# A two-layer perceiver block: the last stage by tiles, its first tile woven into the latent attention before it

## The chip, the cores and the metric

The kernel runs on one core of a Trainium2 chip, in one launch. What counts is the device time of one execution in microseconds; the profile gives one such execution instruction by instruction. Engines are named as in the profile: PE (TensorE matmul), PEld (its weight loads), DVE (VectorE), ACT (ScalarE), POOL (GpSimd), SP (SyncE, which here issues all DMAs).

## The reference

An input `x` of 4 x 64 rows of 256 passes six residual blocks, each on a layer norm of `x`. The first five are a cross attention over 1,024 context rows, a self attention, a mixture of experts, a second cross attention and a self attention over a latent of 64 columns. The sixth, in which the change lies, is the sum of a dense and a sparse ("mosa") attention with eight heads of 64 each:

```python
def _mosa_branch(X, router_w, wqkv, wo):
    scores = jnp.einsum('bth,hn->bnt', X, router_w)
    _, idx = jax.lax.top_k(scores, k)              # k = 64 // 8 = 8 rows for each head
    gates = jax.nn.sigmoid(jnp.take_along_axis(scores, idx, axis=-1))
    Xg = jnp.take_along_axis(X[:, None], idx[..., None], axis=2)
    Q, K, V = jnp.split(jnp.einsum('bnkh,hnd->bnkd', Xg, wqkv), 3, axis=-1)
    Q, K = _rope(Q, pos, 32, 10000.0), _rope(K, pos, 32, 10000.0)
    att = jnp.where(causal, Q @ K.T / 8, -jnp.inf)
    AV = softmax(att) @ V * gates                  # put back at the rows idx
    return out @ wo
def _dense_branch(X, wqkv, wo):                    # the same for all 64 rows, without router and gates
    ...
x = x + _mosa_branch(norm(x), ...) + _dense_branch(norm(x), ...)
```

## The kernel before

The 256 rows are two tiles of 128 (t = 0, 1), each with two batches of 64. Every engine has one program, written out by hand and run in order; engines meet in semaphores only. A bank is one eighth of PSUM, 512 fp32 columns. The sparse branch is computed on all rows: what the router didn't select gets a penalty of -1e30 ahead of the softmax.

Three stages matter here. The second cross attention runs over eight pairs of heads (`PAIRS_C`); into its later pairs the first tile of the latent attention (stage 4, names with `e_`) is woven already. Behind it come the last rows of its output projection (L1122 to L1129), then the latent attention's second tile by itself: norm, `e_queries_keys(1)`, two `e_scores(1, u)`, values, softmax on DVE and ACT, `e_transposes`, `e_values`, `e_out(1)` (L1130 to L1144). Only then comes the last stage (`f_`), both tiles together in each step: the norm's transposes, the router (`f_rt`), projections of queries and keys for both branches (`L1154` to L1162), rotations on DVE, transposes (`f_transposes`), values, scores, softmax, output projection. `keep_clock(n, bank)` issues n matmuls whose result nobody reads (L505 PE MATMUL ps<-cst, bf16).

Matrix products that need more than one rounded part are split: `mm_split` adds high x high, low x high and high x low, six matmuls for a contraction of 256, in the type fp32r. The high parts of the query and key weights are copied by ACT (`wqk_high_part`), the low parts subtracted by POOL (`wqk_low_part`); those of the value weights likewise (L1572, L498). A product in plain fp32 shows as two instructions in the profile.

In the last stage's softmax DVE first scales the scores and adds the causal mask (L2105), then takes the maxima (`less_max`), ACT takes the exponentials, DVE normalises. For an index in `WIDE` the maxima are subtracted and the sums taken by DVE, and ACT does one instruction of 512 columns in place of eight of 64. The selection's penalty reaches PSUM by one fp32 matmul from `negp`, which DVE has spread over four pairs of heads (L2069).

On DVE these lines stand between the selection and the first rotation:

```python
for r in range(PAIR8):
    nc.vector.tensor_scalar(negp[:, :, r, :], neg8.rearrange("p (t k) -> p t k", t=TT), const("pairpick")[0:E, r:r + 1], None, ALU.mult)
dve.wait_ge(f_e, 1)
link(nc.vector.tensor_scalar_add(gate8, gate8, 1.0))
link(nc.vector.reciprocal(gate8, gate8))
nc.vector.tensor_tensor(gate8, gate8, sel8, ALU.mult).then_inc(f_neg, 1)
...
rotate(0)
```

## Time and profile before

| what | us |
|---|---|
| timed runs | 457.05, 462.57, 465.12; median 462.57 |
| profiled execution, whole | 457.5 |
| its span, first to last instruction | 455.7 |
| mean granted TensorE clock | 0.992 of full speed |
| PE busy | 413.2 |
| DVE busy | 242.3 |
| ACT busy | 212.2 |
| POOL busy | 86.3 |

The span runs from the first instruction to the last; the 1.8 us around it belong to the execution's time but to no instruction. Times of single instructions are counted from the span's start. Busy times of different engines overlap. Fillers count as busy.

### The profile page before, as it was taken

How to read it: one execution, taken by the hardware profiler on the slowest of the kernel's cores; microseconds unless marked ns; L12 is line 12 of the kernel's file. 1: busy time of each engine (PE TensorE's matmuls, PEld its weight loads, DVE VectorE, ACT ScalarE, POOL GpSimd, SP SyncE). 2: the span in 40 equal slices, each digit the busy share in tenths (PEclk: the TensorE clock that was granted, in tenths of full speed). 3: DMA queues.
4: the chain of work that ended last, by engine and by line, in shares of the span. 5: the costliest groups of instructions: out<-in, count | busy, mean ns of one | idle time of the engine just before them, and what ended most of it. 6: DMA issues, size and time to landing. Idle time of an engine off the chain costs nothing.

```text
span 455.7 us, 8339 instructions
## 1 busy us (share of the span) xinstructions
PE 413.2 (91%) x3405; PEld 314.0 (69%) x3405; DVE 242.3 (53%) x482; ACT 212.2 (47%) x481; POOL 86.3 (19%) x79
## 2 busy tenths in 40 slices
PE   7699999999998988899889899999999996888997
PEld 4487787787876564454467778888987784456756
DVE  5666564665546386332365642363464533777571
ACT  2456475474554362112224645563647741334561
POOL 2140210400000302000041934009002551031000
PEclk9999999999999999899999999999999999989999
DMA  8502009100002798114393200200700013000000
GB/s 243 199 1 93 2 5 427 56 1 0 1 4 94 280 431 304 60 23 175 109 381 163 95 0 1 93 0 1 276 2 1 0 24 163 0 2 1 1 1 24
DMA packets 6682, 42.63 MB, mean 94 GB/s; under 512 B 817, under 2 KB 1457, under 8 KB 3826
## 3 DMA queue, kind: packets, MB, share of 16 engines
q1 hardware_dynamic: 6642, 42.06, 24.2%
q8 instruction: 29, 0.48, 0.4%
q14 instruction: 11, 0.09, 0.1%
HBM read 41.80 MB, written 0.26 MB: 92 GB/s over the span
## 4 chain that ended last, share of the span: by engine, by line
PE 68%; DVE 21%; ACT 6%; issue 3%; POOL 1%; DMA 1%; DVEq 0%; ACTq 0%
PE ps L505 59%; PE ps L641 3%; DVE work L1693 3%; PE ps L947 2%; DVE nmax L1935 2%; DVE ctxN L1700 2%; DVE arena L2069 1%; ACT wide L1361 1%; ACT work L1444 1%; DVE keyS L1645 1%; DVE probT L1693 1%; PE ps L1171 1%; DVE probT_low L1645 1%; DVE stats L1629 1%; ACT probT_high L1258 1%
## 5 line engine op out<-in xcount | busy, mean ns | idle before, releaser
L440 POOL TENSOR_TENSOR ctxT_parts<-wide,ctxT_parts 128x512 fp32r<-128x512 f32 x24 | 32.1, 1378 | 98.1 <-DVE ctxT_parts L1650 98.1
L1693 DVE CUSTOM_DVE_ANT_0 work<-ps,fside 128x1024 f32<-128x1024 f32 x24 | 29.3, 1222 | 37.4 <-PE ps L505 37.4
L1258 ACT ACTIVATE ctxN<-ps 128x512 f32<-128x512 f32 (+1 forms) x37 | 22.2, 599 | 50.7 <-PE ps L641 42.4
L505 PE MATMUL ps<-ctxT_parts,qp_high 128*128 128x512 f32 x128 | 38.2, 401 | 0.0
L1935 DVE TENSOR_REDUCE nmax<-ps 128x1 f32<-128x1024 f32 x16 | 19.5, 1220 | 31.7 <-PE ps L505 31.7
L505 PE MATMUL ps<-cst 128*128 128x512 bf16 (+1 forms) x126 | 34.3, 405 | 0.0
L505 PE MATMUL ps<-probT_high,natural 128*128 128x256 f32 x256 | 33.1, 286 | 0.9 <-ACT probT_high L1258 0.9
L505 PEld LDWEIGHTS ps<-probT_high,natural 128*128 128x128 f32 x256 | 31.2, 191 | 3.8 <-issue 3.8
L1258 ACT ACTIVATE arena<-ps 128x512 f32<-128x512 f32 (+2 forms) x31 | 17.9, 577 | 27.7 <-PE ps L505 27.7
L1295 ACT ACTIVATE work<-work,nmax 128x1024 f32<-128x1024 f32 x24 | 27.6, 1151 | 2.7 <-DVE nmax L1693 2.4
L505 PE MATMUL ps<-ctxT_parts,wkv_high 128*128 128x512 f32 x64 | 21.6, 419 | 7.1 <-DVE keyS L1645 4.8
L1645 DVE TENSOR_TENSOR probT_low<-ps,probT_high 128x512 fp32r<-128x512 f32 x32 | 20.5, 682 | 13.1 <-ACT probT_high L1258 13.1
L641 PE MATMUL ps<-cst,work 128*128 128x128 f32 x192 | 25.8, 277 | 1.3 <-DVE ctxN L1700 1.3
L423 POOL TENSOR_TENSOR rstd<-vareps,cst 128x1 f32<-128x1 f32 x12 | 6.9, 577 | 104.7 <-DVE vareps L1631 104.6
L505 PE MATMUL ps<-keyS,qop 32*128 32x512 f32 x192 | 26.5, 406 | 0.0
L505 PEld LDWEIGHTS ps<-ctxT_parts,qp_high 128*128 128x128 f32 x128 | 23.2, 188 | 4.8
L641 PEld LDWEIGHTS ps<-cst,work 128*128 128x128 f32 x192 | 21.0, 141 | 8.0 <-issue 7.6
L1258 ACT ACTIVATE probT_high<-ps 128x512 fp32r<-128x512 f32 x32 | 17.3, 594 | 16.3 <-PE ps L947 16.3
L505 PE MATMUL ps<-wkv_high,ctxT_parts 128*128 128x256 f32 x128 | 21.7, 292 | 2.4 <-DVE keyS L1645 2.2
L1700 DVE COPY ctxN<-ps 128x512 f32<-128x512 f32 x32 | 22.0, 686 | 3.2 <-PE ps L641 2.7
L1444 ACT ACTIVATE work<-ps,nmax 128x1024 f32<-128x1024 f32 x16 | 17.8, 1114 | 10.7 <-DVE nmax L1935 10.7
L1258 ACT ACTIVATE xnT<-ps 128x256 f32<-128x256 f32 x12 | 4.6, 384 | 36.9 <-PE ps L532 36.9
(250 smaller groups left out, 873.2 us busy)
## 6 DMA issues: line engine op xcount, KB each, us to landing
ring<-in_experts SPq DMA_DIRECT2D x3, 2176.0 KB, 10.8
wide<-in_experts SPq DMA_DIRECT2D x3, 2176.0 KB, 17.2
wide<-in_ctxT SPq DMA_DIRECT2D x6, 1024.0 KB, 5.1
arena<-in_experts SPq DMA_DIRECT2D x2, 2176.0 KB, 10.1
ring<-in_ctxN SPq DMA_DIRECT2D x3, 1024.0 KB, 8.9
wide<-in_ctxT SPq DMA_DIRECT2D x4, 512.0 KB, 6.1
wide<-in_w_f SPq DMA_DIRECT2D x1, 2048.0 KB, 8.1
ring<-in_w_f SPq DMA_DIRECT2D x1, 2048.0 KB, 7.3
```

The costliest lines, as they stand in the source:

```text
L423: nc.gpsimd.tensor_tensor(rstd[:, t:t + 1], vareps[:, t:t + 1], const("mhalf")[:, 0:1], ALU.pow).then_inc(rstd_ready, 1)
L440: ins = nc.gpsimd.tensor_tensor(ctxT_parts[:, b % 2, 0, c, at], ctxT[:, b % 2, 0, c, at], ctxT_parts[:, b % 2, 1, c, at].bitcast(F32), ALU ...
L505: return nc.tensor.matmul(out, lhsT, rhs, start=start, stop=stop, **kw)
L641: last = nc.tensor.transpose(bank(4 + n // 4)[:, n % 4 * P:(n % 4 + 1) * P], work_a[u % 4][:, n * P:(n + 1) * P], ident)
L947: last = nc.tensor.transpose(bank(4 + n // 4)[:, n % 4 * P:(n % 4 + 1) * P], work[:, u % 3, n * P:(n + 1) * P], ident)
L1258: return nc.scalar.activation(out, in_, ACT.Copy, **kw)
L1295: nc.scalar.activation(work_a[u % 4], work_a[u % 4], ACT.Exp, bias=nmax[:, u:u + 1], scale=-1.0, accum_out=rsum[:, u:u + 1]).then_inc(exp_ ...
L1444: nc.scalar.activation(work[:, u % 3, :], banks(2 * (u % 2), 2), ACT.Exp, bias=nmax[:, u:u + 1], accum_out=rsum[:, u:u + 1]).then_inc(c_p, 1)
L1645: return nc.vector.tensor_tensor(out, in_, high.bitcast(F32), ALU.subtract)
L1693: nc.vector.tensor_tensor_reduce(out=work_a[u % 4], in0=banks(2 * (u % 2), 2), in1=fside[:], scale=-1.0, scalar=BIG, op0=ALU.add, op1=ALU. ...
L1700: nc.vector.tensor_copy(probT4[:, u % 4, 4:8, :].rearrange("p n r -> p (n r)"), bank(5)).then_inc(pT_up, 1)
L1935: nc.vector.tensor_reduce(nmax[:, u:u + 1], banks(2 * (u % 2), 2), AX, ALU.max, negate=True).then_inc(c_max, 1)
```

## The change

The last stage is divided by tiles. Of its first tile the router, the projections, rotations, transposes and values are put into the programs of all engines between the steps of the second cross attention's last pair and of the latent attention's second tile; the fillers that stood there, and those of the last stage, are taken out. The scores of the first tile follow the latent attention's output projection, then the second tile goes by the same steps (`f_...(1, ...)`), mixed with the softmax and outputs of the first.

The scale of the queries moves into ACT's copy out of PSUM. The causal mask and the selection's penalty are added by TensorE into the bank of the scores, as bf16 products: an identity with the mask repeated eight times, and `headpick16`, made on POOL, with the penalty `neg16`. DVE and ACT then read the scores from PSUM. Rotations go by halves of the heads, dense (h = 0) and sparse (h = 1). The values are a plain fp32 product, so the split value weights and their copies go; the value weights' DMA is issued by itself, ahead of the output weights'. Outputs of tile 1, and their projections, go by kind (dense, sparse). Index 1 joins `WIDE`. Several banks and places in SBUF are renumbered so that the stages don't meet (not shown).

```diff
-WIDE = {1: (1, 3), 4: (3,), 5: (3,)}
+F_BANK = (0, 4)
+FV_BANK = ((0, 1), (6, 7))
+FO_BANK = ((2, 3), (2, 3)), ((6, 7), (2, 3))
+GATE_BANK = (7, 1)
+WIDE = {1: (1, 3), 4: (3,), 5: (1, 3)}
...
+            sp.wait_ge(n_low, 4)
+            sp.dma_start(ring[:, WF_QK + WF_O:WF_QK + WF_O + WF_V], d["w_f"][:, WF_QK:WF_QK + WF_V]).then_inc(wv_in, 16)
             sp.wait_ge(c_u, PAIRS_C)
-            sp.dma_start(ring[:, WF_QK:WF_QK + WF_V + WF_O], d["w_f"][:, WF_QK:]).then_inc(wf_in, 16)
+            sp.dma_start(ring[:, WF_QK:WF_QK + WF_O], d["w_f"][:, WF_QK + WF_V:]).then_inc(wf_in, 16)
...
             wqk_low_part(1)
+            pool.wait_ge(c_sc, UNITS_C)
+            nc.gpsimd.tensor_copy(causal16, causal)
+            nc.gpsimd.tensor_copy(ident16, ident)
+            for r in range(PAIR8):
+                ins = nc.gpsimd.tensor_scalar(headpick16[:, r, :], const("headparity")[0:E, :], const("pairpick")[0:E, r:r + 1], None, ALU.mult)
+            ins.then_inc(mask_const, 1)
             rstd_of(4, [1])
             rstd_of(5, [1])
-            pool.wait_ge(wvf_high, 1)
-            for c in range(KC):
-                for h in range(2):
-                    at = slice(h * INNER, (h + 1) * INNER)
-                    ins = nc.gpsimd.tensor_tensor(wvf_parts[1][:, c, at], wv_f[:, c, at], wvf_parts[0][:, c, at].bitcast(F32), ALU.subtract)
-            ins.then_inc(wvf_low, 1)
...
+            def f_project(t, g, terms=range(len(TERMS))):
+                if g == 0:
+                    pe.wait_ge(wqk_low, KC)
+                    pe.wait_ge(xn_low, TT + t + 1)
+                if (t, g) == (1, 3):
+                    pe.wait_ge(f_rtr, 2)
+                last = mm_split(bank(F_BANK[t] + g), lambda a, c: xnT_parts[:, a, c, t * P:(t + 1) * P],
+                                lambda a, c: wqk_parts[a][:, c, g * INNER:(g + 1) * INNER], KC, terms)
+                if len(TERMS) - 1 in terms:
+                    last.then_inc(f_qk, 1)
...
+            def f_values(t, g):
+                pe.wait_ge(wv_in, 32)
+                pe.wait_ge(f_qkTr, 4 * t + 2 * t + 1 + g)
+                for c in range(KC):
+                    last = mm(bank(FV_BANK[t][g]), xnT[:, c, t * P:(t + 1) * P], wv_f[:, c, g * INNER:(g + 1) * INNER], c == 0, c == KC - 1)
+                last.then_inc(f_v, 1)
+            def f_scores(t):
+                pe.wait_ge(f_qkTr, 4 * t + 2)
+                if t == 0:
+                    pe.wait_ge(f_vr, 2)
+                pe.wait_ge(mask_const, 1)
+                for kind in range(2):
+                    mm(bank(F_BANK[t] + kind), ident16, causal16.unsqueeze(1).broadcast_to([P, 8, S]), True, False)
+                pe.wait_ge(f_sel, t + 1)
+                for r in range(PAIR8):
+                    mm(bank(F_BANK[t] + 1)[:, r * P:(r + 1) * P], headpick16[:, r, :], neg16[:, t * P:(t + 1) * P], False, False)
+                pe.wait_ge(f_qkTr, 4 * (t + 1))
...
+                if last_pair:
+                    f_route(0)
...
                     c_out(PAIRS_C - 1)
+                    f_project(0, 0, [0])
...
-            keep_clock(6, 4)
+            f_project(0, 0, [1, 2])
+            f_project(0, 1)
             norm_transposes(4, [1])
-            keep_clock(2, 4)
+            f_project(0, 2, [0])
             e_queries_keys(1)
+            f_transposes(0, 0)
+            e_values_in(1)
             e_scores(1, 0)
             e_scores(1, 1)
-            e_values_in(1)
-            keep_clock(30, 6)
+            f_values(0, 0)
+            f_project(0, 2, [1, 2])
+            f_project(0, 3)
+            f_values(0, 1)
             e_transposes(1, 0)
             e_transposes(1, 1)
-            pe.wait_ge(xnT_ready, LN_AT[5, 0])
+            f_transposes(0, 1)
             e_values(1, 0)
             e_values(1, 1)
-            keep_clock(2, 3)
+            f_gates(0)
             e_out(1)
-            keep_clock(6, 5)
+            f_scores(0)
+            pe.wait_ge(f_growr, 1)
             norm_transposes(5, [1])
...
+            f_project(1, 0)
+            f_route(1)
+            f_project(1, 1)
+            f_project(1, 2)
+            f_project(1, 3)
...
+            f_prob_transposes(0)
+            f_transposes(1, 0)
+            f_prob_transposes(1)
+            f_transposes(1, 1)
+            f_outputs(0, (0, 1))
             f_scores(1)
+            f_values(1, 0)
+            f_values(1, 1)
+            f_gates(1)
+            f_out(0, range(0, 4))
+            f_prob_transposes(2)
+            f_out(0, range(4, 6))
+            f_prob_transposes(3)
+            f_outputs(1, (0,))
+            f_out(0, range(6, 8))
+            f_outputs(1, (1,))
+            f_out(1, range(0, 4))
+            f_out(1, range(4, 8))
...
+            def f_project_out(t, g):
+                act.wait_ge(f_qk, 4 * t + g + 1)
+                copy(qk_f[:, t].rearrange("p g h -> p (g h)")[:, g * 512:(g + 1) * 512], bank(F_BANK[t] + g),
+                     scale=1.0 if g % 2 else D64 ** -0.5).then_inc(f_qkr, 1)
...
+            def f_exp(n):
+                act.wait_ge(sm_max, 8 + n + 1)
+                src = bank(F_BANK[n // 2] + n % 2).rearrange("p (g k) -> p g k", k=S)
+                exp_blocks(n, eight_blocks(n), src, WIDE[5]).then_inc(sm_exp, 1)
...
-                        wqk_high_part(0)
-                        wqk_high_part(1)
+                        for n in range(4):
+                            wqk_high_part(n)
                 else:
                     c_probT(2 * i)
                     c_o_out(i - 1)
                     c_probT(2 * i + 1)
-                    norm_copy(5, [0])
-                    wqk_high_part(2)
-                    wqk_high_part(3)
+                    f_norm_copy(0)
                 c_uT_out(i)
+                if i + 1 == PAIRS_C:
+                    f_sigmoid(0)
                 if i == 4:
                     e_values_out(0)
             c_o_out(PAIRS_C - 1)
+            f_project_out(0, 0)
+            f_project_out(0, 1)
             norm_copy(4, [1])
             e_queries_keys(1)
+            f_transposes_out(0, 0)
+            f_transposes_out(0, 1)
+            e_values_out(1)
             e_exp(1, 0)
-            e_values_out(1)
             e_exp(1, 1)
+            f_values_out(0, 0)
+            f_project_out(0, 2)
+            f_project_out(0, 3)
+            f_values_out(0, 1)
             e_transposes_out(1)
...
-            copy(wvf_parts[0][:], wv_f).then_inc(wvf_high, 1)
...
+            f_transposes_out(0, 2)
+            f_transposes_out(0, 3)
+            f_norm_copy(1)
+            f_exp(0)
+            f_exp(1)
+            f_project_out(1, 0)
+            f_sigmoid(1)
+            f_project_out(1, 1)
+            f_project_out(1, 2)
+            f_project_out(1, 3)
+            f_probs_out(0)
+            f_transposes_out(1, 0)
+            f_transposes_out(1, 1)
+            f_probs_out(1)
+            f_transposes_out(1, 2)
+            f_transposes_out(1, 3)
+            f_outputs_out(0, (0, 1))
+            f_exp(2)
+            f_values_out(1, 0)
+            f_exp(3)
+            f_values_out(1, 1)
+            f_probs_out(2)
+            f_outputs_out(1, (0,))
+            f_outputs_out(1, (1,))
...
+            def f_rotate(t, h):
+                dve.wait_ge(f_qkr, 4 * t + 2 * h + 2)
+                at = slice(16 * h, 16 * h + 16)
+                x1, x2 = qk_f[:, t, at, 0:16], qk_f[:, t, at, 16:32]
...
+            def f_less_max(n):
+                dve.wait_ge(f_sc, n // 2 + 1)
+                less_max(bank(F_BANK[n // 2] + n % 2).rearrange("p (g k) -> p g k", k=S), eight_blocks(n), n, WIDE[5]).then_inc(sm_max, 1)
...
+            f_low(0)
+            f_score(0)
+            f_select(0)
+            f_gate(0)
             norm(4, [1])
+            f_rotate(0, 0)
             e_queries_keys(1)
             e_scores(1, 0)
             e_scores(1, 1)
             e_normalise(1, 0)
             e_normalise(1, 1)
+            f_rotate(0, 1)
             e_transposes_out(1)
             e_merge(1, 0)
             e_merge(1, 1)
+            f_gates(0)
             norm(5, [1])
...
-            for r in range(PAIR8):
-                nc.vector.tensor_scalar(negp[:, :, r, :], neg8.rearrange("p (t k) -> p t k", t=TT), const("pairpick")[0:E, r:r + 1], None, ALU.mult)
...
-                link(nc.vector.scalar_tensor_tensor(dst, bank(n).rearrange("p (g k) -> p g k", k=S), D64 ** -0.5,
-                                                    causal.unsqueeze(1).broadcast_to([P, 8, S]), ALU.mult, ALU.add))
-                less_max(dst, dst, n, WIDE[5]).then_inc(sm_max, 1)
...
+            f_less_max(0)
+            f_low(1)
+            f_less_max(1)
+            f_score(1)
+            f_normalise(0)
+            f_rotate(1, 0)
+            f_normalise(1)
+            f_rotate(1, 1)
+            f_select(1)
+            f_outputs_out(0, (0, 1))
+            f_gate(1)
+            f_less_max(2)
+            f_less_max(3)
+            f_gates(1)
+            f_normalise(2)
+            f_normalise(3)
+            f_probs_out(3)
+            f_outputs_out(1, (0,))
+            residual(5, 0).then_inc(f_y, 1)
+            f_outputs_out(1, (1,))
+            residual(5, 1).then_inc(f_y, 1)
```

## Rows read from the trace of the kernel before

**Rows 1.** The page, part 1: busy time, share of the span, instructions.
```profile
PE 413.2 (91%) x3405; PEld 314.0 (69%) x3405; DVE 242.3 (53%) x482; ACT 212.2 (47%) x481; POOL 86.3 (19%) x79
```

**Rows 2.** The chain of waits from 340 us on: start, us, what.
```profile
404.31 0.42 DVE arena L2057
...
407.04 5.34 DVE arena L2069 x4
...
412.62 1.75 DVE arena L2073
...
418.59 1.97 PE ps L1171 x16
...
442.93 10.17 PE ps L505 x162
453.13 0.42 DVE x L1624
```

**Rows 3.** The timeline, 378 to 403: start, us, engine, line, [idle before].
```profile
378.09 0.42 DVE L1624 TENSOR_TENSOR x<-x,ps 128x256 f32<-128x256 f32 x1 [7.96 <-PE ps L505]
...
380.04 0.41 DVE L1640 TENSOR_SCALAR xn<-x,meanvar,rstd 128x256 f32<-128x256 f32 x1 [0.67 <-POOL rstd L423]
...
385.45 1.97 PE L505 MATMUL ps<-fside,qblk 128*128 128x256 f32 x8 [1.98 <-DVE qblk L1968]
...
388.12 6.64 PE L505 MATMUL ps<-cst 128*128 128x512 bf16 x30
...
393.35 0.69 DVE L1794 TENSOR_TENSOR wide<-wide,rinv 128x512 f32<-128x512 f32 x1
...
395.66 0.69 DVE L1988 COPY spread_a<-ps 128x512 f32<-128x512 f32 x1 [1.63 <-PE ps L1043]
...
398.75 1.13 PE L505 MATMUL ps<-wide,oT 128*128 128x256 f32 x4 [0.78 <-DVE oT L1713]
...
402.34 0.44 PE L532 MATMUL ps<-cst,xn 128*128 128x128 f32 x2 [1.16 <-DVE xn L1640]
```

**Rows 4.** The timeline of PE in the last stage.
```profile
404.21 2.01 PE L505 MATMUL ps<-wqk_high,xnT_parts 128*128 128x512 f32 x4
...
408.65 1.07 PE L505 MATMUL ps<-wqk_high,xnT_parts 128*128 128x512 f32 x4
...
410.01 1.07 PE L505 MATMUL ps<-wqk_high,xnT_parts 128*128 128x512 f32 x4
...
422.46 2.08 PE L505 MATMUL ps<-wide 64*64 64x64 f32 x64
...
445.92 7.17 PE L505 MATMUL ps<-ring,arena 128*128 128x256 f32 x32
```

**Rows 5.** Windows of 6 us: length, busy PE, PEld, DVE, ACT, POOL, PEclk, DMA, GB/s.
```profile
378.00:384.00 6.00, 4.26 (x27) 2.62 (x24) 2.08 (x7) 0.86 (x3) 0.55 (x1) 1.00 0.42 180
...
396.00:402.00 6.00, 3.78 (x44) 1.96 (x44) 2.98 (x10) 0.13 (x1) 0.55 (x1) 1.00 0.00 0
402.00:408.00 6.00, 5.19 (x16) 3.46 (x17) 4.55 (x19) 3.47 (x5) 0.95 (x1) 0.72 0.02 4
```

**Rows 6.** Groups by line and shape (busy, mean ns), and a DMA.
```profile
L486 POOL TENSOR_TENSOR wqk_low<-wide,wqk_high 128x512 fp32r<-128x512 f32 x8 | 10.0, 1280 | 8.6 <-ACT wqk_high L1258 8.6
L461 POOL CAST before<-cst 128x128 bf16<-128x128 f32 x1 | 0.3, 292 | 0.0
L498 POOL TENSOR_TENSOR wvf_low<-ring,wvf_high 128x512 fp32r<-128x512 f32 x4 | 5.2, 1324 | 5.2 <-ACT wvf_high L1258 5.2
L1361 ACT ACTIVATE wide<-wide,nmax 128x64 f32<-128x64 f32 x24 | 8.0, 338 | 3.6 <-DVE nmax L1780 3.6
L1258 ACT ACTIVATE wide<-ps 128x512 f32<-128x512 f32 x12 | 6.4, 601 | 7.7 <-PE ps L1171 6.5 <-PE ps L505 1.2
L2085 DVE TENSOR_TENSOR arena<-ring,cst 128x512 f32<-128x512 f32 x2 | 1.4, 678 | 0.0
ring<-in_w_f SPq DMA_DIRECT2D x1, 2048.0 KB, 7.3
```

355 lines of the change are left out of this document (159 added, 196 removed).

## The prediction

> **What bounds the kernel now.** I read the page first: PE is busy for 413.2 of the 455.7 us [rows 1], but part of that is filler matmuls that keep its clock up, so the share says little. Then the chain of waits, from its end backwards. The reader is to see two things in it. After the router's scores arrive at 404.31, the chain stays on DVE for ten microseconds of eight-row work: spreading the selection mask over the four head pairs takes 5.34 us alone, and the reciprocal of the gates 1.75 us. Only behind them does the first rotation come, then transposes of tile 0 at 418.59, and at the far end 10.2 us of PE work for outputs and output projection, closed by the last residual at 453.13 [rows 2]. The last stage takes 50 us because its two tiles pass one engine after the other. Third I read the timeline of the stretch ahead of it. There the latent attention's second tile is one long handshake: DVE waits 7.96 us for the cross attention's last projection, and PE spends 6.64 us on 30 fillers while DVE and ScalarE do a softmax [rows 3]. That idle room is what the change fills.
>
> Durations below are of the profiled execution: 457.5 us, which is its span of 455.7 and 1.8 around it. The three timed runs have a median of 462.57, 1.1% above it (457.05 to 465.12). About 2%, or 9 us, is what a measurement of this kernel can tell from no change.
>
> **The change, in the order of time.** I follow the queues as they are written and start each step when its queue and its inputs are free.
>
> *Up to the cross attention's end.* PE gains the router matmul of tile 0 ahead of the last value term: two fp32 products of 128 columns, four instructions at the 0.12 us of a 128-column transpose (1.97 us for 16 [rows 2]), 0.5 us. ScalarE does all four weight roundings one pair earlier, 2 us in front of a copy for which it had waited; I take 0.1 us. The first two matmuls of the new projection (0.45 us) hide under the copy of the last attention output, bar 0.1. So the residual that began at 378.09 [rows 3] begins at 378.8, **0.7 us late**. The router's max, replace, sigmoid and gate for tile 0 are ordered in the 7.96 us for which DVE sat idle; on half the columns, without the mask spread, they need some 4 us and end near 377.6, so the cover has 1.2 us to spare.
>
> On SP the value weights' half of the last transfer goes ahead, behind the wait for the fourth context's remainder; nothing queued there is wanted earlier, and half of what landed in 7.3 us [rows 6] is not waited for in the new order. Nothing for both transfers.
>
> The remainder of the second weight half moves on POOL to about 368.5, behind the rstd of the last norm: four instructions of 1.28 us [rows 6] end at 373.6. Then come two casts and four small products for the mask constants. The trace has no POOL product of that shape; between the 0.29 us of a cast and the 1.28 us of a large subtraction [rows 6], the six last 1.8 to 7.7 us. I take 2, as their columns are those of the cast. The next rstd is wanted at about 380.2, so they have 6.6 us of cover; the upper bound would put 1 us on the path. A DVE step beside them may be held for one POOL instruction, as the mask's spread was (1.34 us each [rows 2] while POOL subtracted at 1.32 [rows 6]), which less the spare 1.2 us is 0.1 us; two such holds would be 1.4. I take nothing, the cast being the nearest.
>
> *Latent attention, tile 1.* Under the norm (2.4 us from residual to transposes [rows 3]) PE now projects ten split matmuls, 2.3 us at 1.36 us for six (the distance of two groups' last four [rows 4]). ScalarE's copy of the second projection, 0.60 us [rows 6], stands ahead of the transposed norm's copy and holds it by 0.2 us. DVE rotates half a tile (six steps near the 0.41 us of a 256-column step [rows 3], overlapping, 2.3 us) while PE forms queries and keys. Scores start at 386.4 instead of 385.45 [rows 3]. The softmax chain keeps its length; normalised blocks come at 395.0, against 394.04 now [rows 3]. Beneath it PE does 5.9 us of projections and values where the fillers were.
>
> The step that costs is the second half rotation: it is queued on DVE ahead of the copy of half the transposed probabilities, and needs 2.3 us from 395.0. The copy goes from 395.66 [rows 3] to 397.3, so values and merges follow **1.6 us later** than now, the 0.95 above included, and the output projection of this tile, at 398.75 now [rows 3], runs from 400.35 to 401.45.
>
> *Last stage.* Behind the residual DVE needs 2.4 us again, until 403.9. PE fills this with masks and scores of tile 0: two mask matmuls of 512 columns, four small ones, and 64 score instructions (2.08 us [rows 4]), 2.9 us, ending at 404.4 and 0.5 us in the way. The transposes of the norm start at 404.4 against 402.34 [rows 3]. Here the new kernel is 2.1 us behind, but tile 0 has its scores, which the old one had at 424.5 [rows 4].
>
> Tile 1: copy, rounding and remainder until 406.1; four projections at 1.36 us and the router, 6.0 us, end at 412.1. ScalarE's eight exponentials of tile 0 (8 x 0.34 us [rows 6]) and the copies run beside it. DVE now is what ends last: rotate half (from 410.5), normalise the second kind of tile 0 (1.8 us), rotate the other half, until 416.9. Transposes until 417.95, outputs of tile 0 (64 instructions, 1.3 us, no more than the scores' 2.08) until 419.3, masks and scores of tile 1 until 422.2.
>
> From there PE doesn't wait. Values of tile 1 are in fp32 now. The trace has fp32 matmuls of 256 columns at 0.224 us an instruction (7.17 us for 32, two per product [rows 4]); at 512 columns I estimate twice that, so four instructions make 1.8 us where six split ones took 1.36: 0.45 us worse each time, four times, two of them under the latent softmax and two here. Gates 0.35, values 3.5, output projections 7.2, two probability transposes and two outputs 2.5: 13.5 us, ending at 435.8. The old kernel ends PE at 453.1 [rows 2]. The masked scores' four DVE steps and the rounding of the value weights are gone, but they lay beside this path. Residual and store as now (2.6 us from 453.13): 438.4, **17.3 us less**.
>
> *The clock.* All 66 fillers from the last pair on go (46 around the latent tile, 20 in the last stage, from the diff). PE's granted clock stayed at 2.4 GHz through 378 to 384 with 4.26 of 6 us busy, and fell in the stretch from 402 (0.72 in the mean) behind one with 3.78 of 6 busy [rows 5]; at 1.2 GHz four matmuls took 2.01 us, not 1.07 [rows 4], and 0.28 of 6 us lost is 1.7 us. The new order leaves PE idle for about 3 of 6 us from 395 and for 2.8 of 5 us from 412. The sum so far has every matmul at 2.4 GHz: no fall leaves it as it is, one adds 1.7 us, one in each place 3.4. I take one.
>
> Sum: 455.7 - 17.3 + 1.7 = 440.1, and 441.9 with the 1.8 around it: 0.966 of 457.5. Of the median that is **446 us**.
>
> The Trainium skill ("TensorE: Matmul & The Clock Gate", Part 1: The HAM clock gate) says that the low clock is the default, and that activity releases it. This speaks against taking out the fillers. The fall at 402 agrees; by the rule alone the stretch from 395 on could stay low, which is the third rival.
>
> **Rivals.** *The weave holds the latent tile back.* Each woven step in front of a latent step adds its full length: two projection copies 1.2, half a rotation 2.3, transposes 1.0, their copies 1.2, the other half 2.3, 8.0 us where I count 0.9 (1.6 less the 0.7). That is 7.1 more, about **453**, and 455 with a second fall of the clock. For it: all are in-order queues. Against it: the 7.96 us idle of DVE and the 6.64 us of fillers [rows 3] are where most of these land.
>
> *DVE in tile 1.* If a rotation by halves costs as much as a whole one each time (six steps at 0.68 us [rows 6]), each of the four is 1.6 us longer, three of them on the path, 4.8 us: **451**.
>
> *Slower: the low clock holds.* PE's work from 395 to the end is some 34 us at 2.4 GHz, with 7 us of gaps. If the clock stays at 1.2 GHz without fillers, each instruction doubles as in [rows 4], the gaps absorb 7 us, and 27 us are added to 438.4: 465 in the span, about **472** at the median. It eats the gain of 17.3 when the clock is low for two thirds of that stretch. Against it: from 417 on PE has work without a gap, and by 408.65 the old kernel's clock was back under such work [rows 4].
>
> **How the numbers follow.** Forecast 0.74 (440 to 451), held latent tile 0.13 (451 to 457), DVE in tile 1 0.08 (449 to 454), low clock 0.05 (462 to 476). Two per cent below the median is 453.3: the forecast and most of the DVE case lie below, of the held tile about a quarter. Faster 0.84, same 0.11, slower 0.05. The range takes the forecast with its bounds (442 if the runs come at the profile's time, 438 to 440 with no fall of the clock too) and the first two rivals: 438 to 456.
>
> **What would show it.** In the new profile: no DVE step of 1.3 us on eight rows; the router's reciprocal before 378; the latent scores near 386 and that tile's output projection near 401; the first maxima of tile 0 by 405; the scores of tile 1 finished near 422; PE without gaps from there; a span near 440. I would be wrong if PE's clock were low after 417, if a half rotation took over 3 us, if fp32 values took 3 us each, or if a queue waited where I saw none, most likely DVE ahead of the gates.

## The result, and the profile after

The changed kernel takes **443.94 us** in the median of four runs (441.61 to 444.5), the kernel before 462.19 beside it (457.05 to 465.12): a ratio of 0.963, 95% interval 0.954 to 0.972. Forecast were 446.0 in a range of 438 to 456.

The profiled execution took 443.99 us, of which its span is 442.2. The page's first part answers to [rows 1]: busy time, share of the span, instructions.

```profile
span 442.2 us, 8234 instructions
...
PE 403.1 (91%) x3343; PEld 308.0 (70%) x3343; DVE 239.5 (54%) x496; ACT 207.8 (47%) x468; POOL 84.1 (19%) x81
```

PE lost 10 us of busy time and the span 13.5, so its share is still 91%. As before, the share says nothing; the chain of waits does. It answers to [rows 2]: start, us, what.

```profile
374.78 8.39 PE ps L512 x64
383.19 0.43 DVE x L1701
...
404.54 3.90 PE ps L512 x74
...
410.17 3.76 PE ps L512 x16
...
414.58 0.43 DVE arena L2119
...
420.77 1.09 PE ps L1108 x8
421.86 9.85 PE ps L512 x158
...
433.61 5.98 PE ps L512 x84
439.61 0.42 DVE x L1701
```

Before, the chain of the last stage began with ten microseconds of VectorE's work on eight rows. These are gone from it: from 410.17 it runs through projections, half a rotation, transposes, and then matmuls to the end. The timeline shows the latent tile, and answers to [rows 3]: start, us, engine, line, and in brackets what was idle before and for whom.

```profile
383.19 0.42 DVE L1701 TENSOR_TENSOR x<-x,ps 128x256 f32<-128x256 f32 x1 [1.45 <-PE ps L512]
...
390.57 1.97 PE L512 MATMUL ps<-fside,qblk 128*128 128x256 f32 x8 [0.19 <-DVE qblk L2045]
392.37 1.88 PE L512 MATMUL ps<-ring,xnT 128*128 128x512 f32 x4
393.69 1.02 PE L512 MATMUL ps<-wqk_high,xnT_parts 128*128 128x512 f32 x2
...
398.49 0.69 DVE L1871 TENSOR_TENSOR wide<-wide,rinv 128x512 f32<-128x512 f32 x1
399.09 0.42 DVE L2119 TENSOR_TENSOR arena<-ring,cst 128x256 f32<-128x256 f32 x1
...
401.23 0.68 DVE L2065 COPY spread_a<-ps 128x512 f32<-128x512 f32 x1
...
404.54 1.13 PE L512 MATMUL ps<-wide,oT 128*128 128x256 f32 x4 [1.05 <-DVE oT L1790]
...
408.37 0.44 PE L539 MATMUL ps<-cst,xn 128*128 128x128 f32 x2
```

VectorE waits 1.45 us for that residual where it waited 7.96, because the first tile's router is in the gap. Under the softmax, PE does values and projections where it did 6.64 us of fillers.

**One shift has to be taken off before the steps are compared.** Everything ahead of the changed part is 4.37 us later here than in the profile of before (the transposes of the last probabilities begin at 359.41, not 355.04). The windows show where most of that comes from: length, busy PE, PEld, DVE, ACT, POOL, each with its count of instructions, then the granted clock, the DMA share and GB/s. First after, then before; the last line of each is a fall in the mixture of experts.

```profile
18.00:24.00 6.00, 3.67 (x20) 2.54 (x17) 4.20 (x6) 2.85 (x5) 0.00 (x0) 0.97 0.19 57
24.00:30.00 6.00, 6.00 (x25) 4.22 (x25) 1.95 (x4) 1.48 (x3) 4.99 (x4) 0.50 0.01 3
30.00:36.00 6.00, 6.00 (x48) 5.25 (x48) 2.82 (x5) 3.65 (x7) 0.00 (x0) 0.96 0.00 0
...
192.00:198.00 6.00, 4.67 (x20) 2.48 (x22) 0.05 (x1) 0.93 (x2) 0.00 (x0) 0.72 0.01 3
```

```profile
18.00:24.00 6.00, 3.71 (x18) 2.26 (x14) 4.20 (x6) 2.85 (x5) 0.38 (x1) 1.00 0.02 5
24.00:30.00 6.00, 6.00 (x50) 5.33 (x50) 4.36 (x7) 4.20 (x7) 4.66 (x4) 1.00 0.01 3
...
180.00:186.00 6.00, 4.85 (x23) 2.47 (x24) 3.19 (x17) 2.43 (x5) 1.41 (x2) 0.72 0.66 281
```

Both kernels do the same there. PE waits 2.3 us for the remainder of a key on VectorE, and behind the wait it goes at 1.2 GHz in one execution, with half the instructions done in the same 6 us, and not in the other. This fall makes 3.1 of the 4.37 us: the wait ends at 22.89 and 22.47, 0.42 apart, and the second group of score products behind it begins at 34.00 and 30.49. The other 0.9 come in the mixture of experts, where each execution has one fall to 0.72, the one of after under busier matmuls: between the same two residuals it takes 52.44 us (180.43 to 232.87), before took 51.52.

From the residual of the latent tile to the end of the span, the kernel before took 77.61 us and this one takes 59.01: 18.6 less. Less the 4.37 of the early shift and the 0.73 by which the residual itself comes later, that is the 13.5 us by which the spans differ.

### The profile page after: what moved, and what is told of

Read it like the earlier page. It is cut to its first block, busy times and chain, and to the rows that moved or that the text cites. A ratio compares the mean times of both kernels' runs of the same rounds, so it can differ in the third digit from the quotient of the medians.

```text
span 442.2 us, 8234 instructions
## 1 busy us (share of the span) xinstructions
PE 403.1 (91%) x3343; PEld 308.0 (70%) x3343; DVE 239.5 (54%) x496; ACT 207.8 (47%) x468; POOL 84.1 (19%) x81
## 4 chain that ended last, share of the span: by engine, by line
PE 70%; DVE 19%; ACT 6%; issue 3%; POOL 1%; DVEq 0%; ACTq 0%
PE ps L512 61%; PE ps L648 4%; DVE work L1770 3%; PE ps L954 2%; ACT wide L1412 2%; DVE nmax L2012 2%; DVE ctxN L1777 2%; ACT work L1495 1%; DVE keyS L1722 1%; DVE probT L1770 1%; DVE probT_low L1722 1%; ACT probT_high L1309 1%; PE ps L539 1%; DVE x L1701 1%; PE ps L808 1%
## 5 line engine op out<-in xcount | busy, mean ns | idle before, releaser
L512 PE MATMUL ps<-keyS,qop 32*128 32x512 f32 x192 | 27.8, 422 | 0.0
L648 PE MATMUL ps<-cst,work 128*128 128x128 f32 x192 | 26.6, 283 | 1.3 <-DVE ctxN L1777 1.3
L1309 ACT ACTIVATE probT_high<-ps 128x512 fp32r<-128x512 f32 x32 | 17.3, 594 | 15.9 <-PE ps L954 15.9
L512 PEld LDWEIGHTS ps<-keyS,qop 32*128 32x128 f32 x192 | 17.7, 191 | 6.2 <-issue 2.0
L437 POOL TENSOR_TENSOR natural<-ring,natural 128x512 fp32r<-128x512 f32 x12 | 15.0, 1279 | 31.7 <-DVE natural L2030 31.7
L512 PEld LDWEIGHTS ps<-wkv_high,ctxT_parts 128*128 128x128 f32 x128 | 17.8, 194 | 4.0 <-DVE keyS L1722 2.9
```

The lines of the kernel that those rows point to most:

```text
L437: ins = nc.gpsimd.tensor_tensor(natural_parts[b % 2][:, 0, at], raw_n[b][:, at], natural_parts[b % 2][:, 1, at].bitcast(F32), ALU.subtract)
L512: return nc.tensor.matmul(out, lhsT, rhs, start=start, stop=stop, **kw)
L648: last = nc.tensor.transpose(bank(4 + n // 4)[:, n % 4 * P:(n % 4 + 1) * P], work_a[u % 4][:, n * P:(n + 1) * P], ident)
L1309: return nc.scalar.activation(out, in_, ACT.Copy, **kw)
```

## The experiments

Column "tail" is the time from the latent tile's residual to the end of the span, in the profiled execution, into which nothing of the early part enters. The clock is the mean granted one of that execution. The kernel before had medians of 460.79 to 462.44 beside these runs, which come from several chips, so the ratios compare better than the medians.

| kernel | median us | ratio to before, 95% interval | span, clock | tail |
|---|---|---|---|---|
| before | 462.57 | 1 | 455.7, 0.992 | 77.6 |
| after | 443.94 | 0.963 [0.954, 0.972] | 442.2, 0.988 | 59.0 |
| early_before | 459.74 | 1.000 [0.997, 1.004] | 456.8, 0.989 | 80.0 |
| early_after | 441.05 | 0.959 [0.952, 0.965] | 439.9, 0.988 | 60.4 |
| early_after_2 | 442.07 | 0.958 [0.951, 0.965] | 440.5, 0.988 | 61.7 |
| unwoven | 454.46 | 0.988 [0.982, 0.994] | 452.7, 0.985 | 72.0 |
| before_nofill | 466.05 | 1.015 [1.008, 1.023] | 464.1, 0.952 | 83.8 |
| mask_pe | 456.12 | 0.990 [0.985, 0.995] | 452.1, 0.992 | 74.3 |
| values_fp32 | 456.49 | 0.989 [0.980, 0.999] | 455.8, 0.989 | 76.2 |
| split_values | 446.25 | 0.965 [0.954, 0.975] | 446.2, 0.977 | 68.2 |
| causal_dve | 439.08 | 0.953 [0.945, 0.962] | 436.4, 0.996 | 58.4 |
| causal_dve_2 | 440.06 | 0.953 [0.947, 0.960] | 439.8, 0.988 | 58.3 |
| best | 439.40 | 0.952 [0.945, 0.959] | 439.9, 0.984 | 60.4 |
| best_fill | 439.22 | 0.957 [0.950, 0.963] | 436.8, 0.988 | 57.4 |

### The scatter and the early waits: early_before, early_after

Nine filler matmuls in the first stage of each kernel, in the stretch where PE waits for context pieces and keys.

```diff
                 if s:
                     a_transposes(2 * s - 1)
+                else:
+                    warm_up(9)
                 if first + 1 < len(PIECES):
                     kv_piece(first + 1)
```

> The kernel before, with nine filler matmuls in the first stage, between the fourth and the fifth projection piece, where PE waits 2.3 us for DVE (20.2 to 22.5 us). Nothing else differs. Theory: the scatter of the runs of both kernels is one fall of the granted clock behind this wait, seen in the profile of the changed kernel (0.50 from 24 to 30 us, some 4.4 us lost) and not in that of the kernel before. Then all runs lie near the kernel before at its fastest, 457 us, with no fall ahead of 100 us, and the median is 4 to 5 us under that of the kernel before. Rival: the scatter comes from elsewhere (the loads at the start, the mixture of experts); then the runs scatter from 457 to 465 as now, and the median is unchanged.

> The changed kernel with the same nine fillers. If the fall behind the early wait is what the profile shows, the span is 442.2 less 4.4, 437.8, and the time 439.6 in all runs. Against the kernel before with the same fillers the gain is then 17.3 to 18.2 us, without any difference of the clock in the first stage. Rival: the fall moves to another place, and the time stays at 444.

The wait for the key shrinks from 2.3 us to 0.4, and the fall behind it is gone: none of the eight profiled executions with these fillers has a clock under 1.00 from 24 to 30. Of the six without, after (0.50), unwoven (0.75), before_nofill (0.77) and values_fp32 (0.73) have it, before and mask_pe do not. Yet the median of the kernel before hardly moves, and its interval holds 1. The one of after is 2.9 us lower, but the kernel before beside it is 1.4 lower too and the intervals of the two ratios overlap, so the times alone do not show a gain.

Falls remain elsewhere. Four of the eight executions with the fillers have one ahead of them, from 12 to 18 (0.72 to 0.75 in early_after, causal_dve_2, best and best_fill), and reach the residual near 147 at 147.2 to 147.6 us, where the other four reach it at 145.7 to 146.6. early_before has three windows of them in its last stage (0.72 from 396, 0.85 and 0.86 from 414). So the theory that one early fall makes the scatter is not borne out.

That the falls together make it, wherever they lie, is likely but not shown. Without the two longest of its 13 runs in that batch, the kernel before goes from a span of 454.6 us at a mean clock of 0.992 to 460.7 at 0.981, and early_after from 437.0 at 0.996 to 439.9 and 440.3 at 0.988: some 1.5 to 2.2 us for each 0.004. But the ten runs of early_before do not follow the clock: 455.7 to 458.8 us at 0.992 and 0.993, 458.6 to 459.2 at 0.985.

### What the weave is worth: unwoven

After, with the first tile's projections, rotations, transposes and values put behind the latent tile's output projection, on the queues of PE, ScalarE and VectorE, and 40 of the fillers put back. The early router stays.

```diff
-                    f_project(0, 0, [0])
...
-            f_project(0, 0, [1, 2])
-            f_project(0, 1)
+            keep_clock(6, 3)
             norm_transposes(4, [1])
-            f_project(0, 2, [0])
+            keep_clock(2, 3)
...
             e_out(1)
+            f_project(0, 0)
+            f_project(0, 1)
+            f_project(0, 2)
+            f_project(0, 3)
+            f_transposes(0, 0)
```

> The changed kernel with the first tile's projections, rotations, transposes and values not woven: on PE, ScalarE and DVE they stand, in the same order among themselves, behind the latent attention's output projection, whose fillers are back in its gaps (40 in all). The router of the first tile stays woven. Theory: the weave is worth the first tile's chain from its first projection to its scores, less what it holds the latent tile back: the projections would start near 405 us instead of 381.6, their copies, the second half rotation, values and transposes follow, and the first tile's scores end near 420.8 instead of 408.4: 12 us longer than the changed kernel, 456 at its clock, and still 5 under the kernel before. Rival, that the gain comes from the router's chain and the tiles in the last stage alone and the weave only moves work: not over 3 us longer, 447.

The median is 10.5 us over that of after, the tail 13.0. Some 1.6 of that tail is a fall of the clock from 384 to 396 (0.90 and 0.81), beside which the wide scores took 3.01 us. The weave is thus worth 11 to 13 of the 18.6 us, and the rest of the change the remaining 5.6 to 7.2. This rest was not split up in the new order; two of its parts are priced in the old one below.

That it holds the latent tile back by 0.7 us only is read from its two residuals. From one to the next (383.19 to 405.71) after takes 22.52 us, before took 21.83 (378.09 to 399.92). The first rival asked for 7 us here.

### What the fillers were worth: before_nofill

The kernel before without its 66 fillers from the last pair on.

```diff
-            keep_clock(6, 4)
...
-            keep_clock(2, 4)
...
-            keep_clock(30, 6)
...
-                    if kind:
-                        keep_clock(1, 4 + 2 * t)
```

> The kernel before without its 66 fillers from the last pair of the cross attention on; their results are read by nobody. Theory: in the kernel before nothing else runs on PE under the latent softmax (6.6 us), so the granted clock falls to 1.2 GHz there and again in the last stage, at 100% more for each matmul while it is low: 2 to 6 us longer than the kernel before. In the changed kernel the woven work stands where the fillers were, which is why its clock stayed at 2.4 GHz without them. Rival: the fillers do nothing, the clock stays, and the time is that of the kernel before, or up to 1 us less for fillers that hold up a step.

```profile
384.00:390.00 6.00, 4.02 (x17) 3.76 (x18) 1.75 (x4) 1.58 (x4) 0.00 (x0) 0.50 0.00 0
390.00:396.00 6.00, 5.08 (x12) 3.46 (x11) 4.12 (x7) 2.12 (x13) 0.00 (x0) 0.55 0.01 3
396.00:402.00 6.00, 1.97 (x8) 1.57 (x8) 3.69 (x7) 2.33 (x8) 0.00 (x0) 0.74 0.00 0
402.00:408.00 6.00, 3.33 (x36) 2.01 (x36) 2.35 (x8) 0.00 (x0) 0.00 (x0) 0.50 0.00 0
408.00:414.00 6.00, 4.25 (x10) 2.12 (x11) 2.90 (x15) 1.86 (x4) 0.55 (x1) 0.50 0.00 1
```

These are its windows; the granted clock is the third number from the end. PE goes at 1.2 GHz for most of 30 us, and the tail grows by 6.2 us; the latent tile alone grows from 21.8 to 26.6 us (380.29 to 406.86). In the same stretch after has no fillers either, and its clock is 1.00 in every window; there PE has projections and values under the softmax. That this work is what keeps the clock up is the nearest reading, but no run took the fillers out of unwoven to test it. The third rival, that the clock stays low without fillers to the end and adds 27 us, is wrong for the new order; in the old one it comes in part, with the clock back at 1.00 from 420.

### Single parts on the kernel before: mask_pe, values_fp32

```diff
-            link(nc.vector.tensor_scalar(neg8, sel8, -1.0, FAR, ALU.add, ALU.mult))
-            for r in range(PAIR8):
-                nc.vector.tensor_scalar(negp[:, :, r, :], neg8.rearrange("p (t k) -> p t k", t=TT), const("pairpick")[0:E, r:r + 1], None, ALU.mult)
+            link(nc.vector.tensor_scalar(neg16, sel8, -1.0, FAR, ALU.add, ALU.mult))
...
+                for r in range(PAIR8):
+                    mm(bank(2 * t + 1)[:, r * P:(r + 1) * P], headpick16[:, r, :], neg16[:, t * P:(t + 1) * P], r == 0, False)
```

> Only one part of the change, on the kernel before: the selection mask goes to TensorE in bf16 (four small products a tile), VectorE writes it once as 8x256 and no longer spreads it over the four pairs. Theory (the spread sat on the path): its 5.34 us go, the reciprocal follows the mask at once, and the rotation no longer starts at 414.73 behind the reciprocal but at about 412.2, when ScalarE has copied the fourth projection bank: 2.5 us less from the residual of the latent tile to the end (77.6 to about 75.1 us in the profile). The four GpSimd instructions of 0.6 us for the constants are hidden. Rival: something else holds the rotation to 414.7, and nothing is gained. The median scatters by more than this by the clock, so the stretch in the profile decides.

```diff
-                    ins = nc.gpsimd.tensor_tensor(wvf_parts[1][:, c, at], wv_f[:, c, at], wvf_parts[0][:, c, at].bitcast(F32), ALU.subtract)
...
-            copy(wvf_parts[0][:], wv_f).then_inc(wvf_high, 1)
...
-                    mm_split(bank(4 + g), lambda a, c: xnT_parts[:, a, c, t * P:(t + 1) * P],
-                             lambda a, c: wvf_parts[a][:, c, g * INNER:(g + 1) * INNER], KC).then_inc(f_v, 1)
+                    for c in range(KC):
+                        last = mm(bank(4 + g), xnT[:, c, t * P:(t + 1) * P], wv_f[:, c, g * INNER:(g + 1) * INNER], c == 0, c == KC - 1)
```

> Only another part of the change, on the kernel before: the values from fp32 weights, so that GpSimd's subtraction (5.18 us at 407.05) and ScalarE's copy (1.89 us) are gone. Theory (the subtraction slows VectorE beside it): the mask spread L2069, 1.33 us each beside it, falls to about 0.3 to 0.4 us each, the reciprocal from 1.74 to about 1.0, and the rotation then starts with the fourth copy at about 412.2: 2.5 us less ahead of it; behind it the four value groups cost TensorE some 0.5 us each more than split ones, 2 us: together 0.5 us less, between 1.5 less and 0.5 more. Rival: the spread is slow of itself (strided write of 8 partitions), stays at 1.3 us, and only the 2 us more are left.

VectorE's lines at the start of the rotation, first in mask_pe, then in values_fp32:

```profile
407.10 1.74 DVE L2078 RECIPROCAL arena<-arena 8x256 f32<-8x256 f32 x1
...
410.37 1.08 DVE L2087 TENSOR_TENSOR arena<-ring,cst 128x512 f32<-128x512 f32 x1 [0.62 <-ACT ring L1265]
411.38 1.78 DVE L2088 TENSOR_TENSOR arena<-ring,cst 128x512 f32<-128x512 f32 x1
413.08 0.68 DVE L2089 TENSOR_TENSOR arena<-ring,cst 128x512 f32<-128x512 f32 x1
```

```profile
408.60 1.13 DVE L2062 TENSOR_SCALAR arena<-arena,cst 8x256 f32<-8x256 f32 x4
409.66 0.28 DVE L2065 TENSOR_SCALAR arena<-arena 8x256 f32<-8x256 f32 x1
409.97 1.74 DVE L2066 RECIPROCAL arena<-arena 8x256 f32<-8x256 f32 x1
```

In mask_pe the rotation starts 32.6 us behind the residual, not 36.6, and its first two steps then run beside GpSimd's subtraction (1.08 and 1.78 us, not 0.68). The first transposes come 2.5 us earlier, which is what was expected, and the tail is 3.3 shorter. The match is partly luck. This execution has no fall of the clock at 402, where the kernel before has one, so the fourth projection's copy ends 32.6 us behind the residual and not 34.1; that saves 1.5 us, and the two steps beside GpSimd lose 1.5 again.

values_fp32 answers the question of why the old mask took 5.34 us [rows 2]: without the subtraction beside it the same four instructions take 1.13. The spread is not slow of itself. The reciprocal is 1.74 us with or without GpSimd, so there the expectation missed; with half the columns it is 0.94 in after. The tail is 1.4 us shorter, at the favourable bound expected, and here too without a fall at 402. Both medians lie some 6 us under the kernel before beside them, more than their tails explain; at one mean clock (0.989) single runs have spans of 454.5 and 455.8 against 456.3. What makes the rest of the 6 us is not shown.

### Splitting the values again: split_values

On early_after: ScalarE's copy, GpSimd's four subtractions behind the latent norm, and split products.

```diff
+            pool.wait_ge(rank_const, 2)
+            for c in range(KC):
+                for h in range(2):
+                    at = slice(h * INNER, (h + 1) * INNER)
+                    ins = nc.gpsimd.tensor_tensor(wvf_parts[1][:, c, at], wv_f[:, c, at], wvf_parts[0][:, c, at].bitcast(F32), ALU.subtract)
+            ins.then_inc(warm_set, 1)
             rstd_of(5, [1])
```

> The kernel after with the early fillers, its values split again: ScalarE copies the high half in the last pair, GpSimd subtracts the low half (4 x 1.3 us) behind the norm of the latent tile. Theory (fp32 values are worth their matmuls because GpSimd's subtraction beside VectorE costs more): the six half-rotation steps or the latent softmax beside it take up to twice as long, 2 to 3.7 us more on the chain, against 0.9 us less on TensorE for the second tile's values: about 2 us more than the 441.1 measured, 443. Rival: the subtraction is hidden in the latent scores and only the 0.9 us on TensorE show: 440.

Its timeline, GpSimd and then VectorE, beside the same step of after, which took 0.42 us:

```profile
379.93 5.36 POOL L511 TENSOR_TENSOR wvf_low<-ring,wvf_high 128x512 fp32r<-128x512 f32 x4
```

```profile
379.99 1.35 DVE L1729 TENSOR_SCALAR xn<-x,meanvar,rstd 128x256 f32<-128x256 f32 x1 [0.68 <-POOL rstd L431]
381.26 1.50 DVE L2131 TENSOR_TENSOR arena<-ring,cst 128x256 f32<-128x256 f32 x1
382.69 1.49 DVE L2132 TENSOR_TENSOR arena<-ring,cst 128x256 f32<-128x256 f32 x1
384.10 1.48 DVE L2133 TENSOR_TENSOR arena<-ring,cst 128x256 f32<-128x256 f32 x1
385.50 0.41 DVE L2134 TENSOR_TENSOR arena<-ring,cst 128x256 f32<-128x256 f32 x1
```

The direction was right and the size was not: 5.2 us more in the median (about 2 expected, and early_after ran on another chip), 7.8 in the tail. Four steps are held for one GpSimd instruction each, and the half rotation ends 3.5 us later behind the residual than in after, inside the 2 to 3.7 expected for held steps. What was left out is what follows: PE's queue has the transposes of that half rotation ahead of the latent scores, the clock falls behind the wait (0.72 from 384, 0.50 from 402), and the scores start 4.7 us late, 1.2 of them by the slower matmuls. The first rival, a woven step in front of a latent step, is thus real; only the steps have to be long for it, and fp32 values are what keeps them short. The Trainium skill ("SBUF — State Buffer", SBUF: two separate sides) says that VectorE and GpSimd take their common pair of ports as an exclusive lock for a whole instruction. These rows agree, and the reciprocal in mask_pe, which lay wholly beside GpSimd's subtraction and kept its 1.74 us, is a step that the lock does not hold.

### The causal mask: causal_dve, and both again

On early_after: the mask added by VectorE, once for each of four blocks of 512 columns, and the two bf16 products with the identity left out per tile.

```diff
-                for kind in range(2):
-                    mm(bank(F_BANK[t] + kind), ident16, causal16.unsqueeze(1).broadcast_to([P, 8, S]), True, False)
...
+                dst = eight_blocks(n)
+                link(nc.vector.tensor_tensor(dst, bank(F_BANK[n // 2] + n % 2).rearrange("p (g k) -> p g k", k=S),
+                                             causal.unsqueeze(1).broadcast_to([P, 8, S]), ALU.add))
```

> The kernel after with the early fillers, its causal mask added by VectorE again (one 128x512 addition of 0.69 us for each of four blocks) and not by TensorE's bf16 products with the identity (0.22 us each). Theory: two of the four additions (first tile) hide in VectorE's idle time while the second tile is projected or delay its rotation by up to 0.7 each, the two of the second tile lie partly beside the gates and the outputs of the first: about 1.0 us more (0.5 to 1.4), 442. Rival: all four are on the path, 2.8 us more, 443.9.

> The kernel after with the early fillers once more, beside causal_dve on one chip. Theory (the causal mask on TensorE is no gain: its products lie on TensorE's dense end, and VectorE's additions in its idle time): about 0.7 us above causal_dve at equal clock. Rival (they gain what I took, 1.0 us): 1.0 below causal_dve.

> The kernel after with the early fillers and the causal mask on VectorE once more, beside early_after_2 on one chip. Theory: 0.7 us below it at equal clock, that is where both show the same mean granted clock. Rival: 1.0 above it.

My first expectation failed: it is no slower. On one chip the medians are 440.06 and 442.07, their ratios' intervals overlap, and at a mean clock of 0.996 the spans were 436.3 and 436.4 against 437.0. The tails settle it. Executions without a fall of the clock there give 59.01 for after, 58.36 and 58.31 for the mask on VectorE: 0.65 to 0.7 us less. VectorE's additions fall into its idle time:

```profile
402.49 0.41 DVE L1716 TENSOR_SCALAR xn<-x,meanvar,rstd 128x256 f32<-128x256 f32 x1 [0.66 <-POOL rstd L430]
402.89 0.69 DVE L2128 TENSOR_TENSOR work<-ps,cst 128x512 f32<-128x512 f32 x1
...
419.99 0.69 DVE L2128 TENSOR_TENSOR work<-ps,cst 128x512 f32<-128x512 f32 x1 [0.22 <-PE ps L512]
```

PE's two products a tile, some 0.5 us, sit in front of scores, in the second tile on a queue that does not wait again. So this one part of the change costs what it takes, and the selection mask earns.

### Two orders on PE: best, best_fill

causal_dve with PE's queue changed in two places:

```diff
+            f_route(1)
             f_project(1, 0)
-            f_route(1)
             f_project(1, 1)
...
             f_prob_transposes(1)
+            f_outputs(0, (0,))
             f_transposes(1, 1)
-            f_outputs(0, (0, 1))
+            f_outputs(0, (1,))
```

and best_fill, which is best with eleven fillers in the waits that are left:

```diff
+            keep_clock(4, 2)
             f_route(1)
...
             f_transposes(1, 0)
+            keep_clock(3, 2)
             f_prob_transposes(1)
             f_outputs(0, (0,))
+            keep_clock(4, 0)
             f_transposes(1, 1)
```

> The kernel after with the early fillers, the causal mask on VectorE, and two orders on TensorE changed: the second tile's router products go ahead of its first projection, into the 1.37 us in which TensorE waits for the low half of the norm, and the first tile's first outputs go ahead of the second half of the second tile's transposes, into the 1.48 us in which TensorE waits for the second half rotation. Theory (both waits are idle time of the path): 0.55 us less for the router, 0.55 to 0.9 less for 32 of the 64 output products, so 1.1 to 1.5 us less than causal_dve from the residual of the latent tile to the end (58.4 us there, so about 57.1), and 438.0 in the median. Rival: the copy of the first probabilities is late and the outputs hold the transposes by as much as they save: 0.5 us less.

> The kernel best with eleven filler products of 0.22 us in TensorE's three waits of the second tile: four ahead of the router's products (a wait of 0.84 us), three ahead of the second transposed probabilities (0.67), four ahead of the second half of the transposes (0.86). Theory (the fall of the clock at 414 to 426, which the profiled executions of early_after, early_after_2 and best have and those of the kernel after and causal_dve have not, comes behind these waits): no window below 0.99 from 396 to 432, some 57.3 us from the residual of the latent tile to the end where best had 60.4, and up to 1.5 us less in the median, 438. Rival: the fall comes whatever fills the waits, and the fillers delay the work behind them by up to 0.3 us each time: 439.5 to 440.5.

The profiled execution of best had a fall, and that of best_fill had none. The windows from 414 on, best first:

```profile
414.00:420.00 6.00, 4.82 (x84) 3.87 (x86) 4.24 (x17) 2.73 (x5) 0.00 (x0) 0.73 0.01 3
420.00:426.00 6.00, 6.00 (x70) 4.57 (x69) 3.84 (x8) 1.07 (x7) 0.00 (x0) 0.70 0.01 3
```

```profile
414.00:420.00 6.00, 5.98 (x143) 4.62 (x143) 5.27 (x19) 2.50 (x5) 0.00 (x0) 1.00 0.01 3
420.00:426.00 6.00, 6.00 (x38) 3.54 (x35) 5.10 (x11) 4.11 (x19) 0.00 (x0) 1.00 0.01 3
```

The tail without a fall is 57.42 us, 0.9 under causal_dve, near the 57.3 expected. In time the two orders show at most in single runs at like clock: a span of 435.1 at 0.996 where causal_dve's had 436.3 and 436.4. The medians of best (439.40), best_fill (439.22) and causal_dve (439.08, 440.06) cannot be told apart. best_fill's spans (435.8 to 438.8) have the lowest median, but its runs take 2.6 to 2.9 us more than their spans where every other kernel here takes 1.7 to 2.0; why is open. All of them are 4 to 5 us under the kernel after, but on other chips, and the intervals of their ratios overlap with its own. The tails without a fall lie 0.7 us (causal_dve) and 1.6 us (best_fill) under its own.

## Why the prediction was right, and where it missed

**The order of time held step by step.** With the 4.37 us taken off, after's steps and the ones forecast: residual of the latent tile 378.82 (378.8), its scores 386.20 (386.4), last normalised block at its end 394.8 (395.0), copy of the spread 396.86 (397.3), its output projection 400.17 (400.35), scores of tile 0 finished 404.07 (404.4), projections of tile 1 from 405.8 (406.1), its rotation from 410.2 to 416.4 (410.5 to 416.9), its scores finished 421.5 (422.2), PE's end 435.2 (435.8). From a common point, the transposes at 355.04 and 359.41, to the end the kernel is 17.87 us shorter; 17.3 was forecast before the clock's term. A half rotation took 2.23 us from its first start to its last end (2.3), four fp32 value instructions 1.88 (1.8).

**The step that failed is the clock's: "I take one".** No fall came in the tail of after's profiled execution; each window from 372 to 438 is at 1.00, also these two, in which PE waited:

```profile
396.00:402.00 6.00, 3.99 (x21) 2.37 (x20) 5.71 (x13) 3.83 (x10) 0.00 (x0) 1.00 0.00 0
...
414.00:420.00 6.00, 4.62 (x28) 3.64 (x26) 5.24 (x15) 3.81 (x7) 0.00 (x0) 1.00 0.00 0
```

It was not excluded, it was a draw: a fall costing 1.4 us stands at 414 in early_after's execution, two costing 2.7 in early_after_2's, one in best's, none in causal_dve's two. With best_fill's fillers in the waits there was none. One execution of each kernel doesn't prove that the waits cause it, but every one of these falls came behind them. In the sum I priced as certain what happens in some executions; only the range had the case without a fall. I took from the profile of before that the clock falls at that place, where it had cost nothing: the copies of the projections that it slowed were done by 412.2, and the rotation behind them waited for VectorE's mask and reciprocal until 414.73 anyway.

**The factor of 1.1% from profile to median** stood for something that I hadn't looked for. The profiled execution of before was one of its fastest, with a clock of 0.992 where most of its runs show 0.978 to 0.985. After's executions had 0.988, and the missing 4.37 us were ahead of the changed part, 3.1 of them in the first stage. Step by step: 446.0, less 4.1 for that factor, less 1.7 for the clock's term, less 0.6 for the tail's other steps, plus 4.4 for what came ahead of the change, is 444.0. So two terms nearly cancelled: the one stands where the other belongs. That the median came within 2.1 us of the forecast is in this part luck; the length of the tail is not. (0.966 of the median is 446.8, which the forecast gives as 446.)

**Terms that were off and cost nothing.** The mask constants took GpSimd 2.98 us and not 2; they ended at 380.95, and the next rstd was wanted at 384.5. I took it that no VectorE step would be held beside GpSimd. Two were, for 1.38 and 1.37 us instead of 0.41 and 0.43, by the remainder of the weights ahead of the constants:

```profile
372.89 1.38 DVE L1717 TENSOR_SCALAR xn<-x,meanvar,rstd 128x256 f32<-128x256 f32 x1 [0.67 <-POOL rstd L430]
375.58 1.37 DVE L1722 TENSOR_TENSOR xnT_parts<-xnT,xnT_parts 128x256 fp32r<-128x256 f32 x1
...
372.82 5.27 POOL L493 TENSOR_TENSOR wqk_low<-wide,wqk_high 128x512 fp32r<-128x512 f32 x4
...
378.49 2.46 POOL L503 TENSOR_SCALAR arena<-cst 8x128 bf16<-8x128 f32 x4
```

The router behind them ended at 381.74, still 1.45 us ahead of the residual, where 1.2 was forecast. It was cover, as I had it.

**One part I valued in the right place with too little behind it.** I wrote that the masked scores' four VectorE steps lay beside the path. causal_dve shows it, and also what follows and I did not say: taking them away cannot gain, and PE's products that replace them cost 0.7 us.

**The rivals.** The held latent tile was wrong for this kernel (22.5 us, not 29) and came in split_values (29.4 us, part of it by the clock). VectorE in tile 1 was wrong: half a rotation costs half. The low clock came in the old order without fillers, and not in the new.

## What to carry to other kernels

Take an anchor ahead of the changed part and compare only what lies behind it, since falls of the clock elsewhere moved this profile by some 4 us, more than most parts of the change. Work that has to be done anyway, woven into another stage's waits, took the place of fillers here; but each woven step must be short on its own queue, so look first at what runs on GpSimd beside VectorE's steps. Before an engine is relieved of work, see whether it was idle there and whether the engine that takes it over is not.

## What the runs showed of the hardware

- GpSimd's subtraction of 128x512 (1.3 us) beside VectorE holds some steps so that they last 1.3 to 1.5 us, about as long as it does: 0.42 to 1.48 us for a 256-column product, 0.41 to 1.35 for a scaled copy, 0.28 to 1.33 for an 8x256 one. A reciprocal of 8x256 took 1.74 us beside it and without it.
- Of one program on one chip, the mean granted clock went from 0.981 to 0.992 from run to run, and its span from 460.7 to 454.6 us. The Trainium skill ("TensorE: Matmul & The Clock Gate", What's actually happening) calls the start of the full clock run-variable; here it is the falls within the run that vary.
- An fp32 matmul of 512 columns took 0.46 us an instruction, twice the 0.224 of one with 256 [rows 4].
- On GpSimd four 8x128 products into bf16 took 0.62 us each, twice the cast of 128x128 (0.29).
